# An attention and routed-experts layer: where the values are projected, when queries and keys are, which engine squares, and how many homes the gathered rows have

**Trace summary.** One profiled execution on the slowest core, in us unless ns is written; L12 is line 12 of the kernel. 1 busy time (PEld: TensorE's weight loads), 2 busy tenths in 40 slices (PEclk: granted clock), 3 DMA queues, 4 the chain that ended last, 5 costly groups with the idle time before them and its releaser, 6 DMA issues.

```text
span 466.3 us, 12357 instructions
## 1 busy us (share of the span) xinstructions
PE 429.5 (92%) x4354; PEld 341.4 (73%) x4355; DVE 346.1 (74%) x684; ACT 294.2 (63%) x514; POOL 158.9 (34%) x186
## 2 busy tenths in 40 slices
PE   8989768999999999789999999999999999999991
PEld 7878436656666666479999999999966666666660
DVE  6987777888888878756566656665659999998733
ACT  1444446768877877556666666666666877687760
POOL 5270002755665666300000000000035564446463
PEclk8999889999999999989999999999999999999996
DMA  8392201334333462345555455454123342332222
GB/s 223 105 425 83 70 15 68 114 109 136 110 127 106 152 210 76 106 133 139 147 151 152 140 149 153 143 146 124 46 66 108 104 146 78 116 110 77 76 58 57
DMA packets 64177, 56.61 MB, mean 121 GB/s; under 512 B 6658, under 2 KB 56324, under 8 KB 63620
## 3 DMA queue, kind: packets, MB, share of 16 engines
q1 hardware_dynamic: 59364, 42.49, 30.3%
q0 software_dynamic: 4096, 8.40, 6.3%
q10 hardware_dynamic: 672, 5.11, 2.6%
HBM read 26.61 MB, written 16.52 MB: 92 GB/s over the span
## 4 chain that ended last, share of the span: by engine, by line
PE 77%; DVE 15%; issue 3%; DMA 2%; ACT 1%; SPq 1%; POOL 0%; POOLq 0%; DVEq 0%
PE pbank L1375 15%; PE obank L1229 11%; PE sbank L1254 10%; DVE maxes L932 6%; PE fbank L1172 4%; PE fbank L1064 4%; PE fbank L1065 3%; PE fbank L1066 3%; PE tbank L1064 3%; PE tbank L1066 2%; PE tbank L1065 2%; PE pbank L1064 2%; PE wbank L1208 2%; PE sbank L1367 2%; PE wbank L1201 2%
## 5 line engine op out<-in xcount | busy, mean ns | idle before, releaser
L932 DVE TENSOR_REDUCE maxes<-sbank 128x4 f32<-128x1024 f32 x128 | 156.6, 1224 | 37.2 <-PE sbank L1254 34.1
L691 ACT ACTIVATE probs<-tbank 128x1024 f32<-128x1024 f32 x128 | 130.9, 1023 | 69.9 <-PE tbank L1259 69.2
L502 POOL DMA_INDIRECT gathered<-results,place_of x64 | 61.4, 959 | 200.8 <-DMA results<-gathered 151.1
L1254 PE MATMUL sbank<-k_bands,q_bands 31*128 31x256 f32 x512 | 64.4, 328 | 14.8 <-DVE maxes L932 12.8
L1375 PE MATMUL pbank<-down_w,probs 128*128 x624 | 76.1, 275 | 0.6 <-ACT gathered L739 0.6
L1254 PEld LDWEIGHTS sbank<-k_bands,q_bands 31*128 31x128 f32 x512 | 38.7, 184 | 51.4 <-DVE maxes L932 38.9
L493 POOL DMA_INDIRECT slots<-X,place_of x64 | 61.8, 966 | 42.2 <-PE tbank L1259 36.0
L1375 PEld LDWEIGHTS pbank<-down_w,probs 128*128 128x128 f32 x624 | 72.7, 192 | 0.7 <-issue 0.7
L1229 PE MATMUL obank<-probs,v_ones 128*32 128x256 f32 x1024 | 70.3, 393 | 0.0
L1259 PE MATMUL tbank<-q_bands,k_bands 32*128 32x256 f32 x512 | 64.4, 329 | 0.0
L1035 DVE TENSOR_TENSOR block_lo<-block_w,block_hi 128x512 fp32r<-128x512 f32 x39 | 27.0, 692 | 47.4 <-ACT block_hi L724 47.3
(11 more groups left out here) (181 smaller groups left out, 828.0 us busy)
## 6 DMA issues: line engine op xcount, KB each, us to landing
block_w<-in_w_up SPq DMA_DIRECT2D x39, 256.0 KB, 2.6
results<-gathered SPq DMA_DIRECT2D x39, 128.0 KB, 1.9
q_bands<-part_hi SPq DMA_DIRECT2D x32, 128.0 KB
k_bands<-part_hi SPq DMA_DIRECT2D x32, 128.0 KB
slots<-q_bands ACTq DMA_DIRECT2D x1, 4096.0 KB, 11.5
gathered<-slots SPq DMA_DIRECT2D x20, 128.0 KB, 2.1
relu_T<-slots SPq DMA_DIRECT2D x19, 128.0 KB, 2.1
q_bands<-part_lo SPq DMA_DIRECT2D x16, 128.0 KB
```

Source lines behind the costliest of these rows:

```text
L502: pool.indirect_dma_start(out=gathered[:, c % 2, k * TT + t, :], out_offset=None, in_=results, in_offset=bass.IndirectOffsetOnAxis(ap=plac ...
L691: nc.scalar.activation(probs[:, j % 4, :], tbank[:], ACT.Exp, scale=SCALE).then_inc(exps_ready, 1)
L932: nc.vector.tensor_reduce(maxes[:, g // 2, :, 2 * pair:2 * pair + 2, g % 2].rearrange("p t q -> p q t"), sbank[:].rearrange("p (q t k) -> ...
L1254: ins_s = nc.tensor.matmul(sbank[:, (2 * k + t) * T:(2 * k + t + 1) * T], q_bands[q:q + TOP, r1, g, s], k_bands[q:q + TOP, r1, g, :], star ...
```

**Timings so far.**

| what | value |
|---|---|
| time, median of 3 runs | 468.48 us (467.18 to 469.93) |
| profiled execution: its time, its span | 468.15 us, 466.3 us |
| busy share PE / DVE / ACT / POOL | 92% / 74% / 63% / 34% |
| chain that ended last | PE 77%, DVE 15%, issue 3%, DMA 2%, ACT 1% |
| maxima on DVE (L932), 128x1024, x128 | 1224 ns each |
| values kept on DVE (L949), 128x256, x16 | 414 ns each |
| square on ACT (L682) / on DVE (L939), 128x512, x15 each | 632 / 682 ns each |
| two-operand ops of POOL: 128x256 (L480), 128x512 (L510) | 742, 1273 ns each |
| indirect DMA on POOL, scatter (L493) / gather (L502), x64 each | 966 / 959 ns each |
| copy of 128x256 from a bank by ACT (L649), x32 | 378 ns each |
| idle time of PE put down to DVE's maxima (the waits) | 12.8 us, 15 times |

**Computes.**

```python
xn = layernorm(x)                                   # (16, 256, 128), float32
qkv = xn @ qkv_w.T + qkv_b                          # 16 heads of 8
attn = softmax(q @ k.T * 8 ** -0.5) @ v
a = attn @ proj_w.T + proj_b

probs = sigmoid(xn @ W_router)                      # 8 experts
topk_probs, topk_idx = top_k(probs, 2)
topk_probs /= sum(topk_probs) + 1e-6
f = square(relu(xn @ W_sh_up)) @ W_sh_down          # shared, 128 -> 512 -> 128
for e in range(8):
    f += combine[:, e:e+1] * (square(relu(xn @ W_up[e])) @ W_down[e])
out = x + a + f
```

**Modification.**

- The separate products of the values are gone. The router's products already cover the columns of the values' weights; each of their 16 halves now goes to `fbank` or `obank` in turn, and ScalarE copies 136 columns of each token tile to a home in SBUF (`keep_route`). Exponentials of the logits are read from there, by three instructions in place of one.
- The addition of the values' bias (`keep_values`) moves from VectorE to GpSimd and reads SBUF.
- From batch 3 on, queries and keys are projected an iteration earlier, at j = 3; their high parts are made at j = 5 and 6, the low parts stay at j = 2 of the next iteration.
- The first half of the shared expert's squares (`hidden0`) moves from ScalarE to GpSimd, and each half of the relu has its own buffer.
- Gathered rows have three homes in place of two; a batch's rows are added three slots behind its last gather.
- The fill matmuls go to `wbank` and wait for `bias_ready`.

```diff
+PROJECT = {(c - 2, 1) if c < 3 else (c - 3, 3): c for c in range(B)}
-FINAL = {(ROUTED_AT + 1 + (c + 1) // 2, 0 if c % 2 else 5): c for c in range(B - 1)}
+GATHER = [(b, j) for b in range(ROUTED_AT + 1, B) for j in (0, 1, 2, 3, 3, 4, 5, 6, 7)]
+FINAL = {divmod(max(b * SLOTS + j + 3, (c + 2) * SLOTS), SLOTS): c for c, (b, j) in enumerate(GATHER[3::4])}
+RING = 3
-        gathered = sb("gathered", [P, 2, 2 * TT, D])
+        gathered = sb("gathered", [P, RING, 2 * TT, D])
+        relu_T1 = sb("relu_T1", [P, 2 * T])
+        v_late = sb("v_late", [P, B - 10, TT * (E + D)])
...
+        def v_home(c):
+            w = TT * (E + D)
+            if c < 7:
+                a = block_w[:].rearrange("p r h -> p (r h)")[:, c * w:c * w + w]
+            elif c < 10:
+                a = block_relu[:].rearrange("p r h -> p (r h)")[:, (c - 7) * w:(c - 6) * w]
+            else:
+                a = v_late[:, c - 10, :]
+            return a.rearrange("p (t w) -> p t w", t=TT)
...
             def collect(n):
-                if n % 4 == 0 and c >= 2:
-                    pool.wait_ge(batch_final, c - 1)
+                if n % 4 == 0 and c >= RING:
+                    pool.wait_ge(batch_final, c - RING + 1)
...
+            def hidden0(c):
+                pool.wait_ge(relu_ready, 2 * c + 1)
+                wait(pool, batch_projected, c)
+                nc.gpsimd.tensor_tensor(hidden_T[:, 0:2, :].rearrange("p c m -> p (c m)"), relu_T[:], relu_T[:],
+                                        ALU.mult).then_inc(hidden0_ready, 1)
+            def keep_values(c):
+                pool.wait_ge(v_kept, c + 1)
+                wait(pool, values_done, (c - 1) * QUADS)
+                nc.gpsimd.tensor_tensor(v_ones[...], v_home(c)[:, :, E:]..., bias_rows[:, 0:D]..., ALU.add).then_inc(v_ready, 1)
...
                 for j in range(SLOTS):
-                    if b > 1 and j == 3:
+                    if j == 2 and b + 1 < B:
+                        keep_values(b + 1)
+                    if j == 3 and b > 0:
+                        hidden0(b - 1)
+                    if j == 5 and b > 1:
                         add_bias(b)
...
+            def keep_route(c):
+                for h, b in enumerate((fbank, obank)):
+                    act.wait_ge(logits_ready, 2 * c + h + 1)
+                    nc.scalar.activation(v_home(2 * c + h), b[:].rearrange("p (t w) -> p t w", t=TT)[:, :, 0:E + D],
+                                         ACT.Copy).then_inc(v_kept, 1)
...
-                if n == 0:
-                    wait(act, hidden1_ready, c)
-                else:
-                    act.wait_ge(hidden0_ready, c + 1)
-                nc.scalar.activation(relu_T[:], fbank[:], ACT.Relu).then_inc(relu_ready, 1)
+                wait(act, (hidden0_ready, hidden1_ready)[n], c)
+                nc.scalar.activation((relu_T, relu_T1)[n][:], fbank[:], ACT.Relu).then_inc(relu_ready, 1)
-            def square(c):
-                nc.scalar.activation(hidden_T[:, 0:2, :]..., relu_T[:], ACT.Square).then_inc(hidden0_ready, 1)
...
             def route(c):
-                for t in range(CHUNK * c, CHUNK * c + CHUNK):
-                    ins = three(fbank[:, t * E:t * E + WIDE], xT_hi[:, cols], xT_lo[:, cols], w_hi[:, 0:WIDE], w_lo[:, 0:WIDE])
+                for h, b in enumerate((fbank, obank)):
+                    wait(pe, v_kept, 2 * c + h - 1)
+                    for t in range(TT):
+                        ins = three(b[:, t * WIDE:t * WIDE + WIDE], xT_hi[:, cols], xT_lo[:, cols], w_hi[:, 0:WIDE], w_lo[:, 0:WIDE])
+                    ins.then_inc(logits_ready, 1)
...
-            def project_values(c):
-                for t in range(TT):
-                    ins = three(pbank[:, t * D:t * D + D], h[:, s], l[:, s], wv_hi, wv_lo)
-                ins.then_inc(v_projected, 1)
...
             def values(c, g):
                 if g == 0:
                     pe.wait_ge(v_ready, c + 1)
+                    if c == 0:
+                        pe.wait_ge(v_kept, B)
...
                     if j == 1:
-                        if Q:
-                            project(b + 2)
+                        if (b, j) in PROJECT:
+                            project(PROJECT[b, j])
...
-                        if N:
-                            project_values(b + 1)
+                        if (b, j) in PROJECT:
+                            project(PROJECT[b, j])
```

More of the change, by code:

```diff
@@ L214, in build @@
         logits_ready = sem("logits_ready")
+        v_kept = sem("v_kept")
         exp_logits_ready = sem("exp_logits_ready")
@@ L241, in build @@
         result_stored = [sem("result_stored0"), sem("result_stored1")]
-        rows_gathered = [sem("rows_gathered0"), sem("rows_gathered1")]
+        rows_gathered = [sem(f"rows_gathered{c}") for c in range(RING)]
         batch_final = sem("batch_final")
@@ L252, in build @@
         bands_placed = [sem("bands_placed0"), sem("bands_placed1")]
-        v_projected = sem("v_projected")
         v_ready = sem("v_ready")
@@ L355, in bands @@
                 r = c % 2
-                sp.wait_ge(qk_hi_ready, c + 1)
+                sp.wait_ge(qk_hi_ready, 2 * c + 2)
                 if c == 1:
@@ L444, in _ @@
                 if b == 6:
+                    sp.wait_ge(v_ready, 7)
                     for q in range(4):
@@ L498, in collect @@
                 c, k, t = n // 4, n // 2 % 2, n % 2
-                if n % 4 == 0 and c >= 2:
-                    pool.wait_ge(batch_final, c - 1)
+                if n % 4 == 0 and c >= RING:
+                    pool.wait_ge(batch_final, c - RING + 1)
                 pool.indirect_dma_start(
-                    out=gathered[:, c % 2, k * TT + t, :], out_offset=None, in_=results,
+                    out=gathered[:, c % RING, k * TT + t, :], out_offset=None, in_=results,
                     in_offset=bass.IndirectOffsetOnAxis(ap=place_of[:, k, c * TT + t:c * TT + t + 1], axis=0),
-                ).then_inc(rows_gathered[c % 2], 16)
+                ).then_inc(rows_gathered[c % RING], 16)
             def split(src):
@@ L551, in place @@
                     pool.wait_ge(places_ready, k + 1)
+            def hidden0(c):
[6 more added lines that the diff above has]
+                wait(pool, values_done, (c - 1) * QUADS)
+                nc.gpsimd.tensor_tensor(
+                    v_ones[:, c % 2, :, :].rearrange("p t (h c) -> p t h c", c=VW)[:, :, :, 0:HD],
+                    v_home(c)[:, :, E:].rearrange("p t (h d) -> p t h d", d=HD),
+                    bias_rows[:, 0:D].rearrange("p (h d) -> p h d", d=HD).unsqueeze(1).to_broadcast([P, TT, NH, HD]),
+                    ALU.add).then_inc(v_ready, 1)
             pool.wait_ge(bias_ready, 1)
+            pool.wait_ge(v_ones_set, 2)
+            keep_values(0)
             sent, fetched = 0, 0
@@ L574, in _ @@
                         after_scores(b, j)
-                        for _ in range(2 if j == 3 else 1):
+                        for _ in range(GATHER.count((b, j))):
                             collect(fetched)
@@ L626, in routing @@
                 if (b, j) == (0, 2):
-                    act.wait_ge(logits_ready, CHUNKS)
-                    nc.scalar.activation(table(0).rearrange("p t e -> p (t e)"), fbank[:, 0:TILES * E], ACT.Exp,
-                                         scale=-1.0).then_inc(exp_logits_ready, 1)
+                    act.wait_ge(v_kept, B)
+                    for c0, c1, a in ((0, 7, block_w), (7, 10, block_relu), (10, B, v_late)):
+                        n = (c1 - c0) * TT
+                        a = a[:].rearrange("p r h -> p (r h)")[:, 0:n * (E + D)].rearrange("p (t w) -> p t w", t=n)
+                        nc.scalar.activation(table(0)[:, c0 * TT:c1 * TT, :], a[:, :, 0:E], ACT.Exp, scale=-1.0).then_inc(exp_logits_ready, 1)
                 if (b, j) == (1, 0):
@@ L635, in routing, with high_qk @@
                     nc.scalar.activation(counts, fbank[:, 0:TILES * E + E], ACT.Copy).then_inc(counts_kept, 1)
-            def high_qk(c):
+            def keep_route(c):
[3 more added lines that the diff above has]
+                                         ACT.Copy).then_inc(v_kept, 1)
+            def high_qk(c, qk):
                 act.wait_ge(qk_projected, c + 1)
                 wait(act, bands_placed[c % 2], 96 * (c // 2))
[L640 to L643, removed]
+                nc.scalar.activation(part_hi[:, c % 2, qk, :], pbank[:, qk * T:qk * T + T], ACT.Identity,
+                                     bias=bias[:, qk:qk + 1]).then_inc(qk_hi_ready, 1)
             def keep_output(c, n):
@@ L677, in last_relu @@
                                      ACT.Relu).then_inc(last_relu_ready, 1)
-            def square(c):
-                act.wait_ge(relu_ready, 2 * c + 1)
-                wait(act, batch_projected, c)
-                nc.scalar.activation(hidden_T[:, 0:2, :].rearrange("p c m -> p (c m)"), relu_T[:], ACT.Square).then_inc(hidden0_ready, 1)
             def body(b):
@@ L695, in body @@
```

(58 more changed lines are left out.)

**Forecast.** The prediction took TensorE as the bound in the first full iterations; 4.6 us there, 3 us in the late iterations and 3 us in the tail made about 10.5 us off 468.5, so 458 us, between 453 and 464.5.

**Effect.** Slower: a run takes 2.1% more time than it did.

The changed kernel takes 479.42 us (median of 10 runs, 477.62 to 482.89) against 469.5 us for the kernel before (median of 10 runs made beside it, 467.18 to 472.6); the ratio is 1.0206, 95% interval 1.017 to 1.0243. It got 2.1% slower, where 458 us was forecast.

What follows compares the result with a forecast made beforehand.

Steps and rivals of the forecast that it cites:

- GpSimd has room, and the squares are wanted two slots later, so they arrive in time.: GpSimd, every iteration: 0.74 + 1.27 us added to 13.02 of 20 us busy fits; squares should arrive in time.
- the strongest way to the other side: Squares queue behind GpSimd's scatters and gathers; TensorE waits some 1.5 us in 14 iterations, 21 us back; slower: chance 0.07.
- TensorE bounds the first full iterations, so six matmuls less are 0.66 us less.: Iterations 2 to 8: TensorE busy 19.91 of 20 us; dropping the values' six matmuls saves 7 x 0.66 = 4.6 us.
- The late iterations win 0.5 us each.: Six late iterations: VectorE loses 0.41 us of values' bias, TensorE 0.66 us; 0.5 us each taken, 3 us.
- The tail wins 3 us with a third home.: Tail: with three homes the last gather, landing at 462.0 us, can go earlier; 3 us taken.
- The start comes out even.: Start: VectorE gains three additions of 0.41 us, ScalarE pays 16 copies of about 0.4 us, plus bank waits; nothing net.

**Why the prediction was wrong.**

The prediction was 458 us, between 453 and 464.5; measured were 479.42 us against 469.5. The main cause of the outcome is the half of the squares that went to GpSimd. With them back on ScalarE, and all else of the change kept, the kernel took 470.35 us, 9.1 us less. Moved alone in the kernel before (with the residual's bias two slots later, as in the change), they took it from 469.73 to 479.17 us; 4.3 us of that falls behind iteration 13, where the changed kernel loses nothing, so the equal size is in part chance. Without them the other parts come out even (0.3% slower than the kernel before, interval 0.04 to 0.52%), where they were to win 10.5 us.

*The step that failed: GpSimd has room, and the squares are wanted two slots later, so they arrive in time.* Their cost was put at nothing. The room was read from a busy share, 13.02 of 20 us. The share does not show what stands in front of the squares in GpSimd's queue, nor who else is held up.

- In iteration 1 the squares stood behind the placing of the rows, which itself waited for VectorE. TensorE waited 3.94 us for them, and during that wait its granted clock fell to 1.2 GHz, for 6.8 us (0.83 of full speed from 80 to 100 us). With the squares (and the values' bias) moved ahead of the placing and nothing else changed the kernel took 473.1 us: 6.3 us of the loss.
- In the steady iterations GpSimd's squares did come in time (TensorE waited for them once, in iteration 1), but VectorE's own half came late: its squares, which read two operands from SBUF, took 1.21 us in iteration 5 and 951 ns on average, in place of 682, and iterations 5 and 6 lost 0.26 us each. They are late where GpSimd's addition of the residual's bias, moved by the change too, stands right behind a scatter or gather. GpSimd's squares delay that pair: in iteration 5 it begins 0.42 us ahead of VectorE's squares, which then take 1.21 us; with GpSimd's squares back on ScalarE it begins 0.85 us ahead, and they take 0.77 us. With VectorE's half moved to ScalarE, and GpSimd's kept, iterations 5 and 6 fell from 15.53 to 15.15 us and the kernel took 476.02 us, 3.4 us less; most of that, 3.1 us, came in the late iterations. No run put the residual's bias back into its old slot with the squares on GpSimd, so the share of each is not told apart.

The page "SBUF — State Buffer" of the Trainium skill, section "SBUF: two separate sides", says that VectorE and GpSimd share a pair of SBUF ports as an exclusive lock, held for a whole instruction, and that an instruction of VectorE with two SBUF inputs takes part in it against an instruction of GpSimd that reads SBUF. The trace agrees for GpSimd's additions and multiplications: in iteration 11 VectorE's squares lay over the residual's bias (393.95 to 394.69 us), took 1.74 us and ended 0.57 us behind it. An indirect DMA of GpSimd alone held up none of the 14 squares over it in the kernel before. Why the squares wait from the scatter on where a bias stands behind it (issued at 149.73 us, they end 0.67 us after the scatter) is not shown.

The 479 us that the prediction named as the strongest way to the other side was met in size and not in kind. It supposed a wait of 1.5 us for GpSimd in each of 14 iterations; the runs show one long wait in iteration 1, and instructions of VectorE held up by GpSimd's. That the number fits is luck.

*TensorE bounds the first full iterations, so six matmuls less are 0.66 us less.* This failed too. From 19.91 busy us in 20 it was read as the bound, but an iteration is eight rounds (slots) of scores, maxima and scores again over one buffer, and a round takes at least the 1.23 us of the maxima and the 0.60 us until the next scores are there, 1.82 us: no slot of iterations 2 to 7 was shorter in any of the eight kernels. Three of the eight slots of iteration 5 already stood at 1.82 us before the change. The slots of iteration 5 (from maxima to maxima, us):

| kernel | j=0 | 1 | 2 | 3 | 4 | 5 | 6 | 7 | sum |
|---|---|---|---|---|---|---|---|---|---|
| before | 1.82 | 2.06 | 1.92 | 1.89 | 2.06 | 1.82 | 1.82 | 1.87 | 15.27 |
| after | 1.82 | 1.82 | 1.93 | 1.95 | 2.27 | 2.05 | 1.82 | 1.87 | 15.53 |
| after, squares on ScalarE | 1.83 | 1.83 | 1.93 | 1.95 | 2.03 | 1.86 | 1.88 | 1.86 | 15.15 |

The projection of queries and keys, which left the second slot, gave 0.24 us there; the values' products, gone from the fourth slot, made room for it and gave nothing. The rest became wait: TensorE waited 21.0 us for maxima in all, 12.8 before. With the squares back on ScalarE an iteration won 0.12 us, not 0.66. Two lines of VectorE's timeline with the squares back on ScalarE show the floor, in a slot with little work for TensorE:

```profile
150.00 1.23 DVE L978 TENSOR_REDUCE maxes<-sbank 128x4 f32<-128x1024 f32 x1 [0.60 <-PE sbank L1287]
151.83 1.23 DVE L978 TENSOR_REDUCE maxes<-sbank 128x4 f32<-128x1024 f32 x1 [0.60 <-PE sbank L1287]
```

*The late iterations win 0.5 us each.* They lost: iterations 9 to 13 took 84.0 us, 79.1 before. VectorE did lose the values' bias, but the new plan of additions was not priced at all. It puts additions into slots that already hold VectorE's squares or the low parts, and beside GpSimd's instructions. With the squares back on ScalarE these iterations still took 83.9 us; with the old slots for the additions as well they took 80.0 us, and the kernel went from 470.35 to 466.46 us. Moving VectorE's half of the squares out of those slots, the additions left as they are, brought them to 80.9 us: so most of the cost comes of the two together in a slot. (In the two slower of these four kernels iteration 13 also has a stretch at 1.2 GHz, 0.93 of full speed from 410 to 435 us, and in the two faster ones none.) The new plan and the third home alone left the kernel before at 468.85 us (469.83 beside it).

*The tail wins 3 us with a third home.* This held, and was a little more: from iteration 14 to the end 40.7 us in place of 44.6.

*The start comes out even.* In four of the kernels GpSimd's squares don't hold up iteration 1, because they are on ScalarE or ahead of the placing; there iteration 2 begins at 84.0 to 85.8 us (87.0 before). One of these, the kernel before with only the third home and the new plan of additions, has the old start, so a gain of one to three microseconds is not told from chance.

What stays open: iterations 2 and 4 are longer by 1.1 and 0.8 us in each kernel that has the values' bias on GpSimd, whether or not the squares are there. The trace shows where: VectorE's small instructions for the blocks' experts (508 ns each on average, 245 before) run beside that bias, and the maxima follow them without idle time. But the bias was not put back alone. Iteration 3 takes 16.6 us in the three kernels that have the whole change with GpSimd's squares kept, and 15.3 to 15.4 in the others; the granted clock fell to 1.2 GHz in it in those three and in none of the others, and why it fell is not shown. Iteration 8 and the experts' stage took 162.5 us before, 163.7 in the changed kernel and 164.2 to 165.7 in the others. Part of that is the clock: around TensorE's wait of 3.3 to 4.2 us for the stage's first rows it fell to 1.2 GHz, for about 3.4 us in the first two and for about 10.2 us in the others (0.92 and 0.77 of full speed from 195 to 217 us). Of the 1.2 us between the first two, 0.9 us is that wait (4.2 us, 3.3 before); why it is longer is not shown.

**What to carry to other kernels.**

A busy share says whether an engine has time, not when: before work is moved to an engine with an ordered queue, look up what stands ahead of it in the very iteration with the longest wait, and which instruction of another engine its neighbours in time hold up. In a loop of two engines over one buffer, price the round trip first; work taken from an engine in a slot that is already at the round trip's floor becomes wait. A plan that sets pieces of work by when their data come should also be read slot by slot for what already stands there.

**What the runs showed of the hardware.**

An indirect DMA of GpSimd (0.96 us) did not by itself hold up an instruction of VectorE with two operands in SBUF: in the kernel before 14 squares of 128x512 lay over one and took 680 to 693 ns. An addition or multiplication of GpSimd did: two additions of VectorE, 0.60 us undisturbed, took 1.39 us beside GpSimd's squares (372.21 to 373.29 us). With such an addition right behind an indirect DMA, VectorE's squares took up to 1.74 us. VectorE's maxima, which read a bank of PSUM, kept their 1222 ns (1224 before) with GpSimd busy 192 us in place of 159. GpSimd's multiplication of 128x512 took 1049 ns, against 632 ns as a square on ScalarE and 682 ns on VectorE.
